# Attention: query bias and output bias as TensorE products with a row of ones

### What is the reference?

```python
q = x @ Wq.T + bq
k = x @ Wk.T + bk
v = x @ Wv.T + bv
q, k, v = (split(q), split(k), split(v))
q = jax.nn.softmax(q, axis=-1)
k = jax.nn.softmax(k, axis=-2)
state = jnp.einsum('bhnd,bhne->bhde', k, v)
out = jnp.einsum('bhnd,bhde->bhne', q, state)
...
out = (out - mu) * jax.lax.rsqrt(var + EPS) * ln_g + ln_b
return out @ Wo.T + bo
```

### What does the change do?

TensorE accumulates each bias in PSUM: ahead of each 128x128 product of queries or outputs goes a product of a row of ones (one row, 128 columns) with the bias row (one row, 128 columns), with start on it and stop on the product behind it. VectorE's reduction and subtraction of the query softmax now read the queries from PSUM, the subtraction writing them to SBUF; the addition of the query bias is gone. GpSimd's addition of the output bias is gone, with its semaphore.

```diff
--- before.py
+++ after.py
@@ -944,7 +944,7 @@
             def t(n, shape, dt=F32):
                 return sb(scope, f"attn_{n}", shape, dt)
 
-            normed_rows, bias_added, columns, columns_copied = s("normed_rows"), s("bias_added"), s("columns"), s("columns_copied")
+            normed_rows, columns, columns_copied = s("normed_rows"), s("columns"), s("columns_copied")
             k_done, q_done, v_done, k_max, k_exped = s("k_done"), s("q_done"), s("v_done"), s("k_max"), s("k_exped")
             q_centred, q_exped, q_ready, v_copied = s("q_centred"), s("q_exped"), s("q_ready"), s("v_copied")
             k_turned, k_copied, state_done, state_ready = s("k_turned"), s("k_copied"), s("state_done"), s("state_ready")
@@ -965,10 +965,6 @@
                 kmax, head, means = t("kmax", [P, 1]), t("head", [P, BT * HEADS]), t("means", [P, D])
                 bk = vec[:, V_BK:V_BK + 1]
 
-                def along(which):
-
-                    return row[:, which:which + D].unsqueeze(1).broadcast_to([P, BT, D])
-
                 def tiles(ap):
                     return ap.rearrange("p (t d) -> p t d", t=BT)
 
@@ -1027,7 +1023,8 @@
                             if front:
                                 wait(pe, q_centred, j)
                                 for k in range(BT):
-                                    last = pe.matmul(cut(bank[2], k), cut(xT[p], k), wq, start=True, stop=True)
+                                    pe.matmul(cut(bank[2], k), const("ones")[0:1, :], row[0:1, R_BQ:R_BQ + D], start=True, stop=False)
+                                    last = pe.matmul(cut(bank[2], k), cut(xT[p], k), wq, start=False, stop=True)
                                 last.then_inc(q_done, 1)
                             if back:
                                 pe.wait_ge(state_ready, b + 1)
@@ -1057,7 +1054,8 @@
                                 pe.wait_ge(affine, b + 1)
                                 wait(pe, added, b)
                                 for k in range(BT):
-                                    last = pe.matmul(cut(bank[2 + r], k), cut(xT[r], k), wo, start=True, stop=True)
+                                    pe.matmul(cut(bank[2 + r], k), const("ones")[0:1, :], row[0:1, R_BO:R_BO + D], start=True, stop=False)
+                                    last = pe.matmul(cut(bank[2 + r], k), cut(xT[r], k), wo, start=False, stop=True)
                                 last.then_inc(projected, 1)
 
                         pe.wait_ge(kept, BATCHES)
@@ -1129,7 +1127,7 @@
                         def stage(front, back):
                             if front:
                                 j, p = front
-                                front_own.start(7 * j)
+                                front_own.start(6 * j)
                                 v.wait_ge(k_done, j + 1)
                                 front_own(v.tensor_reduce(kmax[:], bank[1][:], AX.X, ALU.max))
                                 front_own(v.tensor_scalar(kbias[p][:], kmax[:], bk, -1.0, ALU.add, ALU.mult))
@@ -1145,9 +1143,9 @@
                             if front:
                                 v.wait_ge(q_done, j + 1)
                                 wait(v, q_turned, j - 1)
-                                front_own(v.tensor_tensor(qx[p][:], tiles(bank[2][:]), along(R_BQ), ALU.add))
-                                front_own(v.tensor_reduce(head[:], heads(qx[p][:]), AX.X, ALU.max))
-                                v.tensor_tensor(heads(qx[p][:]), heads(qx[p][:]), by_head(head[:]), ALU.subtract).then_inc(q_centred, 1)
+                                q = bank[2][:].rearrange("p (h d) -> p h d", d=HD)
+                                front_own(v.tensor_reduce(head[:], q, AX.X, ALU.max))
+                                v.tensor_tensor(heads(qx[p][:]), q, by_head(head[:]), ALU.subtract).then_inc(q_centred, 1)
                             if back:
                                 v.wait_ge(kept, b + 1)
                                 for k in range(BT):
@@ -1160,12 +1158,11 @@
                                 front_own(v.tensor_reduce(head[:], heads(qx[p][:]), AX.X, ALU.add))
                                 front_own(v.reciprocal(head[:], head[:]))
                                 v.tensor_tensor(heads(qx[p][:]), heads(qx[p][:]), by_head(head[:]), ALU.mult).then_inc(q_ready, 1)
-                                assert front_own.n == 7
+                                assert front_own.n == 6
 
                         stages(v, stage)
                         v.wait_ge(measured, BATCHES)
                         row_norm(v, own, mix_stats[:], mix_rstd[:], mix_shift[:], D, scope, "attn_mix")
-                        v.wait_ge(bias_added, BATCHES)
 
                         def norm(which):
                             j, p = which
@@ -1189,15 +1186,6 @@
 
                         norm((0, 0))
                         stages(v, project)
-
-                    @block.gpsimd
-                    def _(pool):
-
-                        @turns(pool, BATCHES)
-                        def _(i):
-                            pool.wait_ge(normed_rows, i + 1)
-                            part = sequence(X, i)
-                            pool.tensor_tensor(part, part, along(R_BO), ALU.add).then_inc(bias_added, 1)
 
 
         def mamba():
```

### What does the profiler show before the change?

How to read it: one execution, slowest core, us unless ns; L and a number is a source line. 1 busy time by engine, 2 the same in 40 slices (tenths; PEclk the granted TensorE clock), 3 DMA queues, 4 the chain that set the end, 5 groups by cost and what they waited for, 6 DMA issues and landing times. The chain is left out here.

```text
span 1344.1 us, 21846 instructions
## 1 busy us (share of the span) xinstructions
PE 919.6 (68%) x5920; PEld 779.4 (58%) x5921; DVE 686.0 (51%) x2380; ACT 439.3 (33%) x868; POOL 546.2 (41%) x543
## 2 busy tenths in 40 slices
PE   4128804866215804999879736899996799997891
PEld 4116703655204703679878735667673776897891
DVE  5673335877572325604334263377786754243443
ACT  1004403632002401434334314444541324443441
POOL 1017072100007162155776420567662006477754
PEclk9999956977557955899899958899996969998996
DMA  9503310000003310022222230000001002132227
GB/s 371 238 9 118 91 51 13 1 1 1 0 2 103 104 51 20 10 57 71 78 77 77 69 97 1 0 1 0 0 1 50 13 1 55 44 84 75 83 57 199
DMA packets 84886, 79.77 MB, mean 59 GB/s; under 512 B 12912, under 2 KB 76144, under 8 KB 83536
## 3 DMA queue, kind: packets, MB, share of 16 engines
q1 hardware_dynamic: 71504, 50.09, 13.0%
q0 software_dynamic: 13312, 28.86, 6.5%
HBM read 42.26 MB, written 36.64 MB: 59 GB/s over the span
## 5 line engine op out<-in xcount | busy, mean ns | idle before, releaser
L904 POOL DMA_INDIRECT token_y<-b_y,b_goes_to x142 | 137.9, 971 | 101.2 <-ACT b_y L576 72.5
L482 PE MATMUL bank<-b_bxT,b_bw 128*128 128x128 f32 x1136 | 156.6, 282 | 29.9 <-DVE b_bxT L750 29.6
L482 PEld LDWEIGHTS bank<-b_bxT,b_bw 128*128 128x128 f32 x1136 | 141.2, 196 | 35.7 <-DVE b_bxT L750 34.8
L898 POOL DMA_INDIRECT sorted_a<-a_xn,a_pos x64 | 62.4, 975 | 227.5 <-DVE a_pos L712 208.6
L491 PE MATMUL bank<-w2B,b_hT 128*128 x1136 | 151.9, 277 | 0.0
L898 POOL DMA_INDIRECT sorted_b<-b_xn,b_pos x128 | 125.6, 981 | 38.8 <-issue 36.6
L491 PEld LDWEIGHTS bank<-w2B,b_hT 128*128 128x128 f32 x1136 | 140.0, 194 | 0.1
L750 DVE COPY b_bxT<-bank 128x128 f32<-128x128 f32 x142 | 41.0, 289 | 177.2 <-PE bank L475 177.2
L569 ACT ACTIVATE b_hT<-bank 128x512 f32<-128x512 f32 x142 | 84.8, 597 | 117.6 <-PE bank L482 115.3
L920 POOL DMA_INDIRECT a_got<-slot_y,a_pos x64 | 60.9, 951 | 86.1 <-DMA slot_y<-a_y 67.2
L748 DVE COPY b_bw<-w1B 128x512 f32 x142 | 64.0, 451 | 35.9 <-issue 30.8
(11 more groups left out here) (434 smaller groups left out, 2094.2 us busy)
## 6 DMA issues: line engine op xcount, KB each, us to landing
b_rows_in<-sorted_b SPq DMA_DIRECT2D x142, 65.0 KB, 1.9
b_got<-token_y SPq DMA_DIRECT2D x32, 256.0 KB, 5.3
a_rows_in<-sorted_a SPq DMA_DIRECT2D x78, 64.0 KB, 1.9
slot_y<-a_y SPq DMA_DIRECT2D x78, 64.0 KB, 1.6
sorted_b<-zeros SPq DMA_DIRECT2D x4, 1170.0 KB, 22.4
w1B<-in_b_w SPq DMA_DIRECT2D x2, 2048.0 KB, 14.5
sorted_a<-zeros POOLq DMA_DIRECT2D x4, 640.0 KB, 13.8
wconv<-in_m_conv SPq DMA_DIRECT2D x1, 2304.0 KB, 14.7
```

Source lines behind the costliest of these rows:

```text
L482: last = pe.matmul(bank[2 + q][:, c * P:(c + 1) * P], bw1[q][:, c * P:(c + 1) * P], bxT[q][:], start=True, stop=True)
L898: pool.indirect_dma_start(sorted_x, bass.IndirectOffsetOnAxis(ap=pos[k][:, tile:tile + 1], axis=0), xn[:, tile, :], None).then_inc(landing ...
L904: pool.indirect_dma_start(token_y, bass.IndirectOffsetOnAxis(ap=goes_to[j % GROUP][:], axis=0), y[j % GROUP][:], None) \
```

### What were the times without the change?

| | us |
|---|---|
| median of 3 executions | 1345.83 (1345.34 to 1349.87) |
| the profiled execution | 1346.19 |
| its span in the profile | 1344.1 |
| TensorE busy | 919.6 (68%) |
| VectorE busy | 686.0 (51%) |
| ScalarE busy | 439.3 (33%) |
| GpSimd busy | 546.2 (41%) |
| attention, from about 212 to 318 us of the span | about 106 |

### What happened to the run time?

Change in run time: +3.9%.

The kernel became slower: 1400.3 us median (1398.09 to 1403.28) against 1347.26 us of the kernel before in the same comparison, ratio 1.0394 with a 95% interval of 1.0365 to 1.0422. That is 53 us more, outside the forecast range of 1350.5 to 1360.5.

A forecast was written before the change was run, and what follows sets the result against it. Attention's two loops were taken to set the change, with TensorE and VectorE waiting on each other: +4.9 us in the first and about +5 in the second, +9.9 on 1345.8, gave 1355.7 us, range 1350.5 to 1360.5.

The forecast's parts named there:

- four more with a row of ones stream just as many columns, so I add 1.06 us: First loop of attention, per sequence: four one-row products add 1.06 us, all before VectorE may start.
- its first step: Second loop of attention, first step: products took 2.08 us at half clock; forecast to lose 1 to 2 us.
- the 3.06 forecast: Second loop of attention: a cycle of product and addition takes 2.00 us and would take 3.06.
- The frame of the sum: Attention's two loops: first +4.9 us, second about +5 us, GpSimd's addition on no path; together +9.9 us.
- GpSimd's addition: Output bias addition in attention: claimed to be on no path, so no time was credited for removing it.
- VectorE's saving: First loop, per sequence: bias addition removed, 0.69 us, subtraction maybe 0.2 more; only about 0.45 us comes back.
- ScalarE's copy: First loop: the mix copy VectorE's statistics need, ending 1.75 us after the queries began; statistics before started at 2.28 us.
- 4.9 and about 5 were forecast: Attention: first loop +4.9 us (+0.6 us seven times, about as much in the first sequence); second loop about +5 us.
- The way to the other side: Both loops: one-row products under half of 1.06 us each sequence, kernel about 1343 us; faster by over 0.5%: 0.03.

### Why was the prediction wrong?

The main cause: TensorE alternated between products of one row and products of 128 rows, and at each change of height the weight load was no longer hidden under the matmul before. A product then started every 0.415 us instead of 0.22 at the high clock, and in the second loop of attention the granted clock stayed at 1.2 GHz to the end. With the bias products made 128 rows high, the same in number, place and columns, the kernel took 1357.4 us instead of 1400.3.

- **The step that failed: "four more with a row of ones stream just as many columns, so I add 1.06 us".** The columns were right, the neighbours were left out. Four products took 0.89 us before (the 1.06 of the forecast held the tail of the last), and eight alternating ones take 8 x 0.415 = 3.32 us, so the addition is 2.43 us a sequence, 1.5 of it at the eight changes of height. A sequence in the middle of the first loop bears this out: 9.91 us with one-row products in turn with 128-row ones, 8.76 with the one-row products placed together (two changes), 8.38 with all at 128 rows, 7.77 before. With the query bias alone in this form the kernel took 1364.5 us against 1346.8, and the first loop 93.7 us instead of 76.8. The Trainium skill's page "TensorEngine Tiling (Array Packing)", section Key Properties, says that changing the tiling mode, and not only the tile, drains TensorE. No trace shows the mode of a product; if a product of another height is in another mode, the alternation is a row of drains by that rule, and the traces fit this: 0.19 us for each change at the high clock, 0.29 at the half clock (0.72 us a product against 0.43 where the bias products had 128 rows), and the same 0.415 us spacing with 64 rows.
- **The clock was not foreseen.** The forecast priced the second loop at the high clock but for its first step, as in the kernel before, where it came back after about 5 us. In the changed kernel it never did: with the output bias alone as one-row products, and the first loop as before, the clock was 0.50 for the whole loop, 62.4 us instead of 29.3, and the kernel took 1380.4 us. A sequence took 6.84 us instead of the 3.06 forecast. What the half clock alone costs is an estimate: eight products at 0.72 us are 5.8, at 0.415 us 3.3, so about 2.5 us a sequence or 20 of the loop's 33 us. The Trainium skill's page "TensorE: Matmul & The Clock Gate", Part 1, says that the throttled clock is the default and activity releases it. In this trace the profile's busy time did not bring that about: TensorE was busy for 97% of 40 us of that loop and stayed at 0.50. The runs tie it to the changes of height: in the second loop with equal heights the high clock was back after about 6 us, with two changes a sequence after 17, with eight never, whether the short products had one row or 64. In the first loop the same eight changes only delayed it, from about 224 us to 231, so they do not rule out the high clock everywhere. How the hardware judges this was not measured.
- **The frame of the sum was right.** The forecast put both bias products on the path that sets the end, GpSimd's addition on none, and VectorE's saving as partly lost behind ScalarE's copy. At equal heights the kernel took 1357.4 us, ratio 1.0068 (1.0044 to 1.0093), beside the 1355.7 forecast, but that closeness is partly luck. Attention lost 6.8 us there, 2.3 in the first loop and 4.5 in the second, where 4.9 and about 5 were forecast. The first loop was over-sized: sequences in its middle did take about 0.6 us more (8.4 against 7.77), but those at either end only about 0.2 more, and from VectorE's first read of the last queries to the norm it took 9.6 us against 11.4, at a clock of 1.00 where before it was 0.86. The rest of that kernel's excess lies outside attention, where nothing was changed: 3.8 of the 10.6 us by the medians, 6.3 of the 13.1 by the span of its profiled execution.
- **The way to the other side was not taken.** It rested on one-row products costing much less than full ones. Four one-row products placed together took 1.09 us with one change of height, against 0.89 for four full ones. The Trainium skill's page "TensorE: Matmul & The Clock Gate", section Why this matters for your kernels, says that a single product over 32 rows takes the time of one over 128, and this agrees.
- **VectorE's saving was real and worthless.** VectorE did 5.6 us less work, but waited 23.4 us in the first loop for the query products, 2.6 us in most sequences, where it waited about 0.2 before. Such a saving counts only if the engine it hands over to is not made later by more.

### What carries over to other kernels?

A small product slipped between full ones is priced by its neighbours, not by its columns: where the contraction has another height, each change cost 0.19 us at the high clock, and in the second loop a stream of such changes kept the clock at half to the end. Give a bias product the same height as the products around it (zeros and one row of ones: 43 us here), and fall back on a vector engine's addition where TensorE is on the path, since even at equal heights the kernel was 10.6 us slower than before, 6.8 of them in attention. Before forecasting from durations in a trace, check in the weight-load rows whether a load is still hidden, and say which clock the new stream will be granted.

### What was not expected of the hardware?

- A change of height costs the same for one row and for 64 rows: 0.415 us between products in both, 0.22 where heights are equal.
- In the profile the price is inside the busy time of TensorE at the high clock: 0.48 us for a pair of instructions that starts again after 0.41. Only at the half clock does a gap show, 0.22 us ahead of each weight load, put down to issue.
- TensorE was 97% busy for 40 us at a granted clock of 0.50 without getting the high clock, while in the kernel before it got it back about 5 us after its first product of the same loop.
- In the first loop the same eight changes of height a sequence did not keep the clock at half: it was 1.00 in most stretches from about 232 us on.
